# More filler matmuls ahead of the score weights and the first transposes of a four-layer graph kernel

### Which function is being tuned?

```python
h = jnp.maximum(_layernorm(x, axis=-1), 0.0)
x = x + _L0_gnn_ref(h, adj, ...)   # attention over adj, graph sum, MLP
h = jnp.maximum(_layernorm(x, axis=-1), 0.0)
x = x + _L1_gnn_ref(h, adj, ...)   # softmax of edge values, picked by a running count of the edges
h = jnp.maximum(_layernorm(x, axis=-1), 0.0)
x = x + _L2_gnn_ref(h, adj, ...)   # Chebyshev basis of the Laplacian
h = jnp.maximum(_layernorm(x, axis=-1), 0.0)
x = x + _L3_gnn_ref(h, adj, ...)   # attention over pairs
return x
```

```python
h = jnp.einsum('bmi,ih->bmh', x, Wp) + bp
s_src = jnp.einsum('bmh,h->bm', h, a_src)
s_dst = jnp.einsum('bmh,h->bm', h, a_dst)
scores = s_src[:, :, None] + s_dst[:, None, :]
```

### What does the change do?

The two counts of filler matmuls go from 11 and 6 to 24 and 8. Nothing else changes.

```diff
-WARM_UP = (11, 6)
+WARM_UP = (24, 8)
```

### What did one profiled run look like?

One profiled execution on the slowest core, in us unless ns is written; L12 is line 12 of the kernel. 1 busy time (PEld: TensorE's weight loads), 2 busy tenths in 40 slices (PEclk: granted clock), 3 DMA queues, 4 the chain that ended last, 5 costly groups with the idle time before them and its releaser, 6 DMA issues.

```text
span 128.6 us, 2059 instructions; the slowest of 8 cores (125.4 to 128.6 us)
## 1 busy us (share of the span) xinstructions
PE 102.2 (79%) x697; PEld 76.4 (59%) x697; DVE 98.6 (77%) x323; ACT 63.3 (49%) x139; POOL 50.3 (39%) x53
## 2 busy tenths in 40 slices
PE   5829799997762998798293989099999997896790
PEld 1225569695651896254272657057599696785790
DVE  0078999999999889999969696995814526669872
ACT  3006539629706913687294885214334313538610
POOL 7233098970993392444765607811030011300000
PEclk9985555559996589999999999959999999999999
DMA  2799600000000000000000000000000000000004
GB/s 54 176 334 271 268 20 0 8 0 0 0 0 0 3 0 0 0 8 0 0 3 0 0 0 5 0 0 0 0 0 5 0 0 0 0 8 0 0 0 163
DMA packets 1460, 4.26 MB, mean 33 GB/s; under 512 B 293, under 2 KB 554, under 8 KB 1194
## 3 DMA queue, kind: packets, MB, share of 16 engines
q1 hardware_dynamic: 1162, 3.94, 9.5%
q10 hardware_dynamic: 288, 0.20, 0.9%
HBM read 3.61 MB, written 0.52 MB: 32 GB/s over the span
## 4 chain that ended last, share of the span: by engine, by line
PE 49%; DVE 22%; issue 9%; POOL 8%; DMA 6%; ACT 3%; ACTq 0%; POOLq 0%
PE bank L1119 9%; DMA w<-weights 6%; PE bank L1170 4%; PE bank L1134 4%; PE bank L1283 3%; PE bank L1147 3%; PE bank L1177 3%; PE bank L1152 3%; DVE g_pt L786 3%; DVE m_rstd L780 3%; PE bank L1125 3%; PE bank L1126 3%; POOL f_rstd L364 2%; PE bank L1129 2%; PE bank L1015 2%
## 5 line engine op out<-in xcount | busy, mean ns | idle before, releaser
L372 POOL TENSOR_TENSOR s_e<-s_e,s_t 128x512 f32<-128x512 f32 x8 | 9.9, 1272 | 4.9 <-ACT s_e L475 4.9
L1119 PEld LDWEIGHTS bank<-w,s_e 128*128 128x128 f32 x80 | 10.1, 191 | 2.5 <-issue 1.3
L1119 PE MATMUL bank<-w,s_e 128*128 128x128 f32 x80 | 10.6, 277 | 0.6 <-DVE s_e L950 0.6
L481 ACT ACTIVATE s_e<-s_e,s_s 128x512 f32<-128x512 f32 x8 | 5.7, 712 | 5.5 <-DVE s_s L823 5.5
L1015 PE MATMUL bank<-ones 128*128 128x512 f16 x17 | 7.0, 592 | 1.6 <-POOL mhalf L287 1.6
L364 POOL TENSOR_TENSOR p_rstd<-p_rstd,mhalf 128x4 f32<-128x4 f32 x2 | 2.0, 1007 | 14.8 <-DVE p_rstd L775 14.8
L1177 PE MATMUL bank<-s_h,g_pt 128*128 128x128 f32 x64 | 7.7, 278 | 0.0
L1177 PEld LDWEIGHTS bank<-s_h,g_pt 128*128 128x128 f32 x64 | 7.5, 195 | 0.1
L1170 PE MATMUL bank<-ident,s_e 128*128 128x128 f32 x32 | 6.2, 352 | 1.6 <-DVE g_pt L829 1.4
L1134 PE MATMUL bank<-ident,g_pt 128*128 128x128 f32 x24 | 4.1, 300 | 4.0 <-DVE g_pt L786 3.2
L1170 PEld LDWEIGHTS bank<-ident,s_e 128*128 128x128 f32 x32 | 5.1, 185 | 2.9 <-issue 2.4
(11 more groups left out here) (275 smaller groups left out, 324.8 us busy)
## 6 DMA issues: line engine op xcount, KB each, us to landing
adj_n<-adj_rows SPq DMA_DIRECT2D x1, 1024.0 KB, 9.7
adj_t<-adj_cols SPq DMA_DIRECT2D x1, 1024.0 KB, 13.1
w<-weights SPq DMA_DIRECT2D x1, 576.0 KB, 13.9
x_all<-x SPq DMA_DIRECT2D x2, 256.0 KB, 6.8
out<-x_all SPq DMA_DIRECT2D x2, 256.0 KB, 2.1
w<-weights ACTq DMA_DIRECT2D x1, 192.0 KB, 7.6
rows<-vectors SPq DMA_DIRECT2D x1, 192.0 KB, 10.9
cols<-columns ACTq DMA_DIRECT2D x1, 4.0 KB, 6.3
```

The lines of the kernel that those rows point to most:

```text
L372: pool.tensor_tensor(s_e[:, q, t], s_e[:, q, t], s_t[:, q, t], ALU.add).then_inc(S["s_lrelu"], 1)
L481: act.activation(s_e[:, q, t], s_e[:, q, t], ACT.Exp, bias=s_s[:, q, 4, t:t + 1], accum_out=s_s[:, q, 5, t:t + 1]).then_inc(S["s_exp"], 1)
L1119: ins = pe.matmul(b[:, c], f[:, c], m, start=(first and t == 0), stop=(last and t == T - 1))
```

### How fast was the old version?

| | us |
|---|---|
| time, median of 3 runs (129.55 to 129.75) | 129.63 |
| profiled execution, span of the slowest core (core 5) | 128.6 |
| spans of the eight cores | 125.4 to 128.6 |
| TensorE busy on core 5 | 102.2 (79%) |
| VectorE busy on core 5 | 98.6 (77%) |

### What was expected?

It took the first stretch as not bound by TensorE, with VectorE packed until 19.31 us. A direct gain of 0 and 0.1 us from the clock later on led to 129.5 us, range 128.3 to 130.2 us.

### What happened to the run time?

Run time went up by 0.68%.

The changed kernel takes 130.78 us (median of 20 runs, 129.62 to 131.45) against 129.92 us for the kernel before in the same comparison (median of 20 runs, 129.18 to 133.99). The ratio is 1.0068, with a 95% interval of 1.0044 to 1.0093: 0.7% slower, some 0.9 us, and outside the range that was predicted.

A forecast was written before the change was run, and what follows sets the result against it.

The forecast's parts named there:

- the gain that did not come: Taken from the clock later on, in places such as the second graph layer's products: 0.1 us of a possible 1.3 us.
- the direct gain: First 13 us on TensorE, core 5: a faster start moves nothing on VectorE, which takes first scores at 19.31 us; 0.
- The gain of 1.6 us in the first transposes: TensorE, core 5: transposes begin at about 11.5 instead of 13.11 us, going into slack before VectorE's first scores.
- The 13 added fillers run at the high clock and end at 8.8 us: TensorE before the weights land at 8.86 us: 13 fillers at 0.22 us each follow the first row's end at 5.93.
- Nothing but the clock later on can move the end: Second graph layer's products: six matmuls at 0.43 us, worth 1.3 us, might speed up or repeat; 0.1 us taken.
- On the other side: Clock low through all fillers: transposes 3.6 us late, VectorE waits about 3 us, about 132.6 us; slower by over 0.2%: 0.25.

### Why was the prediction wrong?

The main cause: the 15 added matmuls, with their 15 weight loads, lengthen TensorE's code, and the end of the program then often comes later, outside the span of the instructions. The time minus the longest core span is 1.75 us on the mean in 42 runs of the kernel before (1.67 to 1.87) and 2.25 us in 19 runs of the changed one (1.67 to 2.87). With 15 added matmuls of one column, which hardly work, the kernel was 0.55% slower (0.21 to 0.88%) and the difference stood at 2.21 us; with fillers in 32 bits that work as long as those of the change, in one matmul fewer than before, the ratio to the same runs of the kernel before was 1.0003 (0.9973 to 1.0032) and the difference stood at 1.76 us. These two runs show that the added instructions cost the time and not their work; that a late fetch of code is what costs it is argued from the profiles, below.

Of the 1.28 us between the predicted 129.5 and the measured 130.78 us, 0.86 us is the slowdown against 129.92 us, 0.29 us the base (129.63 us, the median of three runs, less 0.13 us gave 129.5), and 0.13 us the gain that did not come.

Point by point:

- VectorE and not TensorE bounds the first 20 us, so the direct gain is 0: right. The first scores on VectorE begin at 17.69 us on the mean of eight cores against 17.77. The gain of 1.6 us in the first transposes, which was to go into slack, was read from the core that ended last, the latest of the eight: there they began at 13.1 us, on the others at 9.1 to 11.9. They now begin at 11.0 to 12.1 us, on the mean 1.0 us later than before (11.65 against 10.65). The slack took this in.
- The 13 added fillers run at the high clock and end at 8.8 us, just as the weights land: half wrong. The spacing of the fillers fell from 0.43 to 0.22 us at 5.0 to 7.4 us by core, so the first 8 to 14 fillers still ran 0.43 us apart, and the row ended at 8.6 to 9.8 us. Of the kernel before, 8.86 us is the latest start of the score weights; on the other seven cores they began at 6.4 to 8.4 us. On three cores VectorE waited 0.8 to 1.0 us for the score weights. It cost nothing that shows: over the runs the mean core span of the changed kernel is 127.18 us, against 127.43 and 127.47 in the runs of the kernel before.
- Nothing but the clock later on can move the end, for a gain of 0.1 us: this is the step that failed. The sum counted the work of the added instructions, and the end of the last instruction as the end of the kernel. The 15 matmuls had a price as code that no row of the span shows: 0.5 us on the mean behind the last instruction (2.25 against 1.75 us).
- On the other side, the clock stays low through all fillers and the kernel takes 132.6 us: this did not happen, the clock rose on all eight cores before the 15th filler. The kernel was slower for another reason.

What the profiles show of that reason: the DMA queue q8 moves instructions in blocks of 16 KB (5 packets, 0.08 MB). With 15 more matmuls its second transfer comes at 44 to 45 us on all cores instead of 50 to 56, while the transfers of q14, the other instruction queue, stay where they were; so q8 carries TensorE's code. In one profile of each kernel, no core with 696, 697 or 699 matmuls had a sixth transfer; with 709 or more it was there on two to seven of eight cores, either at 121 to 125 us, before the end, or 1.9 to 2.3 us after the core's last instruction.

Only the second kind goes with lost time. Where no core had a transfer behind its end, the time minus the longest span was 1.67 to 1.76 us (the changed kernel itself, the one with two added fillers in the second row only, and the 32-bit fillers); where one or more cores had it, 1.97 to 3.06 us (13 fillers added in the first row only, the 15 one-column matmuls, and both kernels with 12 fillers in a later gap). In these four the time is 3.0 to 3.3 us above the span of the core whose transfer came last. If that core set the time, a late transfer costs its core some 1.3 us, as an estimate, and the kernel pays it only where that core's span is within 1.3 us of the longest; that is in line with 0.5 us on the mean. Which core set the time was not seen. The profile of the changed kernel had its two sixth transfers at 123.4 and 123.5 us, before the end, so no profile shows one of its late ends.

The Trainium skill says in "Runtime: NRT & Kernel Launch", section "Instruction fetch mechanics", that each sequencer fetches its code in blocks of 16 KiB, 256 instructions, and that crossing into a new block is mostly hidden. The size agrees with the trace. By the Trainium skill's 256 instructions to a block, the 30 added instructions are, as an estimate, an eighth of a block. "Mostly hidden" agrees with the sixth transfers that came before the end (1.67 us of time minus span in the profile of the changed kernel, as little as without one); with one behind the end the runs differ from it (1.97 to 3.06 us), and there the measurement decides.

The same account would explain why the time at the end falls back with still more code. With 12 fillers in a later gap of the kernel before, all the sixth transfers came after the end, and the time minus the span was 2.72 us on the mean of six runs. With those and the change, six of seven came at 121 to 122.5 us, and it was 1.98 us.

Misleading on the way was the pair of single profiles. All their 0.67 us of difference in the mean span lay in a spell of low clock in the second layer's products at 82 to 90 us, on 5 cores before and on 8 after. Over the runs the mean span does not differ that way, and in the profiles of four other kernels (13 fillers added in the first row only, 2 in the second only, the one-column matmuls and the 32-bit fillers) the stage with the spell, from the third layer's first to its second statistics, took 7.6 to 7.7 us on the mean alike, as it did with the change (7.7); the 7.0 us of the profile before was the exception. Filling the idle time ahead of it took 1.45 us off the mean span of the kernel before, but the changed kernel with the same filling was as fast as that (128.98 and 129.26 us on the mean): the spell is a cost of both kernels.

What stays open: which instructions the sixth block brings and what waits for it was not seen, as the profile ends about there; and in 3 of 19 runs the changed kernel had no extra time at its end. Of the 0.9 us between the two medians the end explains 0.5 us. The spans of the kernel before in that comparison are not on record, and in the later runs the longest spans of the slower kernels are only 0.1 us above those before, so the other 0.4 us has no cause here. The kernel before was itself faster in that comparison, about 129.8 us on the mean (130.71 divided by the ratio of 1.0068), than in the two later ones (130.36 and 130.33 us); against these the changed kernel would be slower by 0.35 to 0.38 us only. No run shows why.

### What carries over to other kernels?

Added instructions can cost something as code, even in idle time: compare the time of the kernel with its longest span, and look for instruction transfers near or after the last instruction. Filler work is better made of few long instructions than of many short ones: here 16 long matmuls in place of the 32 of the change left the time at that of the kernel before (ratio 1.0003), while 15 extra ones that hardly work cost 0.55%. Where eight cores each draw their own clock phases and load times, one pair of profiles shows which spells exist, but not which of them sets two kernels apart; take the mean span over many runs for that.

### What did the runs show of the hardware?

- The end of a program can take longer outside all that the span counts: time minus longest span was 1.67 to 1.87 us in 42 runs of one kernel and up to 2.87 us with 15 more matmuls, up to 3.19 us with 15 that were one column wide.
- The time at the end did not grow steadily with more code: time minus longest span was 2.72 us with 12 added matmuls at another place and 1.98 us with 27. In the one profile of each, the sixth instruction transfer came 1.9 to 2.3 us behind the end on five cores with 12, and some 4 us before it on six of seven with 27.
- With the 24 fillers issued back to back from 1.60 us on every core, the clock, by the spacing of the fillers, rose at anything from 5.0 to 7.4 us; with 11 fillers it had not risen at all on core 0 before the weights came, and its matmuls ran at the low clock until 28 us (the fillers 0.43 us apart), though the clock rows read 1.00 there: in that trace the record of the clock begins with its first rise, at 28.1 us.
- An idle time of 3.18 us ahead of a TensorE stage was followed by low clock on 5 of 8 cores in one execution, on 8 of 8 in another and on 7 of 8 in each of four more; with 12 fillers in it, on none of 16.
